# Two tail norms with tokens on partitions, imaginary sums of the spectra on GpSimd, and new orders of issue

### What does this kernel compute?

```python
x = x + ln(linear_attention_6_layers(ln(x)))          # each layer: attention and a leaky-relu MLP of 4*128
x = x + ln(spiking(ln(x)))                             # COUNT norm
# state space block
u = ln(x) @ Win.T + bin_                               # STATES_IN norm, projection, bias
y = irfft(rfft(u, 2L) * rfft(k, 2L))[:L] + u * Dp      # k depends on the weights alone
x = x + ln(y @ Wout.T + bout)                          # STATES_OUT norm
# gated block
xn = ln(x)                                             # SHIFT norm, then mixed with the token before
out = sigmoid(xr @ W_r) * (relu(xk @ W_k)**2 @ W_v)
x = x + ln(out)                                        # GATED norm: the last one
```

### What was edited?

Three things are changed in the tail, and the orders of all four engines are new.

1. The norm of the state projection's input (`STATES_IN`): the projection takes the raw stream; the variance is taken with the squares as the weights and one column of 1/128 as the moving side, so that it lies with tokens on partitions, one number for each; logarithm and exponential are then of 128x2; VectorE scales and adds the bias in one instruction for each tile of 128 tokens.
2. The last norm: the centring product is turned so that tokens lie on partitions, VectorE takes its statistics (`bn_stats`, `bn_aggr`), ScalarE the root of 128x2, and VectorE scales and adds to the stream. The stream is transposed earlier, behind the `SHIFT` norm's product and ahead of `gate`, and copied by ScalarE behind the last `gate_sigmoid`.
3. The imaginary sum of each pair of spectra goes from VectorE to GpSimd; `inverse` waits for both.

The `GATED` norm's functions and `state_normal` are gone. In the layers no work is added or taken, but the places of many `kernel_slice`, `powers`, `exponents`, `hidden_bias_product` and folds among the rest are new, and a few functions of the two halves have changed places; `fold_first(5)` is now GpSimd's last piece in the layers.

```diff
+            def blocks(row, g):
+                return row.rearrange("p (n b c) -> p b n c", n=2, c=P)[:, g]
...
             def tail_variance(k, h):
                 pe.wait_ge(s["t_sq"], norm(k, h))
+                if k == STATES_IN:
+                    for n, j in enumerate(tiles_of(h)):
+                        last = mm(A[h][:, n:n + 1], tile(SQ[k % 2], j), MEAN[:, 0:1])
+                    last.then_inc(s["t_var"], 1)
+                    return
...
             def project_in(h):
-                pe.wait_ge(s["xn3"], h + 1)
+                pe.wait_ge(s["x2"], h + 1)
                 for n, j in enumerate(tiles_of(h)):
-                    last = mm(tile(B[h], n), tile(XN3, j), WINT)
+                    last = mm(tile(B[h], n), tile(X2C, j), WINT)
...
             def inverse(blk):
                 pe.wait_ge(s["spectra"], blk % 2 + 1)
+                pe.wait_ge(s["imaginary"], blk % 2 + 1)
...
             def gated_centre(h):
                 pe.wait_ge(s["gv"], h + 1)
-                mm(left(B[h]), CENT, half(GV, h)).then_inc(s["gc_ps"], 1)
+                for n, j in enumerate(tiles_of(h)):
+                    last = mm(tile(B[h], n), tile(GV, j), CENT)
+                last.then_inc(s["gc_ps"], 1)
 
             def last_turn(h):
-                pe.wait_ge(s["xf"], h + 1)
-                transposes(left(A[h]), half(XF, h)).then_inc(s["xf_T"], 1)
+                pe.wait_ge(s["x3"], h + 1)
+                pe.wait_ge(s["pr"], 2)
+                transposes(half(pPREP, h), half(X3C, h)).then_inc(s["x3_T"], 1)
...
-            tail_variance(COUNT, 1); spectrum(3); spectrum(4); tail_variance(STATES_IN, 0)
-            tail_variance(STATES_IN, 1); spectrum(5); spectrum(6); project_in(0); project_in(1); spectrum(7)
-            spectrum(8); output_offset(); transform(0); transform(1); inverse(2); inverse(0); inverse(3); inverse(1)
-            warm(6); project_out(0); project_out(1); tail_variance(STATES_OUT, 0); tail_variance(STATES_OUT, 1)
-            warm(7); tail_variance(SHIFT, 0); tail_variance(SHIFT, 1); warm(1); warm(1); warm(1); gate(0); key(0)
-            key(1); gate(1); value(0); value(1); gated_centre(0); gated_centre(1); tail_variance(GATED, 0)
-            tail_variance(GATED, 1); warm(4); warm(1); last_turn(0); last_turn(1)
+            tail_variance(COUNT, 1); spectrum(3); spectrum(4); project_in(0); spectrum(5); tail_variance(STATES_IN, 0)
+            tail_variance(STATES_IN, 1); project_in(1); spectrum(6); spectrum(7); spectrum(8); output_offset()
+            transform(0); transform(1); inverse(2); inverse(0); inverse(3); inverse(1); warm(6); project_out(0)
+            project_out(1); tail_variance(STATES_OUT, 0); tail_variance(STATES_OUT, 1); warm(7)
+            tail_variance(SHIFT, 0); warm(1); warm(1); tail_variance(SHIFT, 1); last_turn(0); last_turn(1); gate(0)
+            key(0); key(1); gate(1); value(0); value(1); gated_centre(0); warm(1); gated_centre(1); warm(4); warm(1)
...
+            def imaginary(g):
+                pool.wait_ge(s["pr"], g + 1)
+                im = blocks(YF[:, SEQ:2 * SEQ], g)
+                tt(im, im, blocks(PR, g), ALU.add).then_inc(s["imaginary"], 1)
...
+                if k == STATES_IN:
+                    a = slice(2 * h, 2 * h + 2)
+                    activation(ULV[:, a], A[h][:, 0:2], ACT.Ln, bias=eps[:, 0:1]).then_inc(s["t_lv"], 1)
+                    act.wait_ge(s["t_lv"], norm(k, h))
+                    activation(URS[:, a], ULV[:, a], ACT.Exp, scale=power).then_inc(s["t_rs"], 1)
+                    return
...
             def last_copy(h):
-                act.wait_ge(s["xf_T"], h + 1)
-                for n, j in enumerate(tiles_of(h)):
-                    last = activation(tile(OUT, j), tile(A[h], n), ACT.Identity, bias=IMV[:, 2 * j:2 * j + 1])
-                last.then_inc(s["done"], 1)
+                act.wait_ge(s["x3_T"], HALVES)
+                for j in tiles_of(h):
+                    last = activation(tile(X3T, j), tile(pPREP, j), ACT.Identity, bias=IMV[:, 2 * j:2 * j + 1])
+                last.then_inc(s["x3_tm"], 1)
+
+            def output_root(h):
+                act.wait_ge(s["g_var"], h + 1)
+                a = slice(2 * h, 2 * h + 2)
+                var = GMV[:, 4 * h:4 * h + 4].rearrange("p (j t) -> p j t", t=2)[:, :, 1]
+                activation(ILV[:, a], var, ACT.Ln, bias=EPSC[:, 0:1]).then_inc(s["g_rs"], 1)
+                act.wait_ge(s["g_rs"], 2 * h + 1)
+                activation(IRS[:, a], ILV[:, a], ACT.Exp, scale=-0.5).then_inc(s["g_rs"], 1)
...
-            def state_normal(h):
-                dve.wait_ge(s["t_rs"], norm(STATES_IN, h))
-                tt(half(XN3, h), half(X2C, h), half(RS[STATES_IN % 2], h), ALU.mult).then_inc(s["xn3"], 1)
-
             def input_bias(h):
                 dve.wait_ge(s["u_ps"], h + 1)
-                tt(tiles(half(U, h)), tiles(left(B[h])), BIN[:, :].unsqueeze(1).broadcast_to([P, TILES // 2, P]),
-                   ALU.add).then_inc(s["u_sum"], 1)
+                dve.wait_ge(s["t_rs"], norm(STATES_IN, h))
+                for n, j in enumerate(tiles_of(h)):
+                    last = stt(out=tile(U, j), in0=tile(B[h], n), scalar=URS[:, j:j + 1], in1=BIN[:, :], op0=ALU.mult, op1=ALU.add)
+                last.then_inc(s["u_sum"], 1)
...
             def spectra(g):
                 dve.wait_ge(s["pr"], g + 1)
-                re, im = blocks(YF[:, 0:SEQ], g), blocks(YF[:, SEQ:2 * SEQ], g)
-                tt(re, re, blocks(PI, g), ALU.subtract)
-                tt(im, im, blocks(PR, g), ALU.add).then_inc(s["spectra"], 1)
+                re = blocks(YF[:, 0:SEQ], g)
+                tt(re, re, blocks(PI, g), ALU.subtract).then_inc(s["spectra"], 1)
...
+            def output_stats(h):
+                dve.wait_ge(s["gc_ps"], h + 1)
+                for n, j in enumerate(tiles_of(h)):
+                    last = nc.vector.bn_stats(IST[:, 6 * j:6 * j + 6], tile(B[h], n))
+                part_done(last)
+                for j in tiles_of(h):
+                    last = nc.vector.bn_aggr(GMV[:, 2 * j:2 * j + 2], IST[:, 6 * j:6 * j + 6])
+                last.then_inc(s["g_var"], 1)
+
+            def output_sum(h):
+                dve.wait_ge(s["g_rs"], 2 * h + 2)
+                dve.wait_ge(s["x3_tm"], h + 1)
+                for n, j in enumerate(tiles_of(h)):
+                    last = stt(out=tile(OUT, j), in0=tile(B[h], n), scalar=IRS[:, j:j + 1], in1=tile(X3T, j), op0=ALU.mult, op1=ALU.add)
+                last.then_inc(s["done"], 1)
```

More of the change, by code:

```diff
@@ L211, in build @@
             "p_part v_part "
-            "t_sq t_var t_lv t_rs x1 fh_ps f_relu fh fy_ps ym spk cnt_ps x2 xn3 u_ps u_sum bands f_ps pr spectra inv_ps "
-            "second back_even back o_ps x3 mixed xp k2_ps k2_relu k_sq g2_ps g_exp g_ln g_sig v2_ps gv gc_ps xf xf_T done stored").split()
+            "t_sq t_var t_lv t_rs x1 fh_ps f_relu fh fy_ps ym spk cnt_ps x2 u_ps u_sum bands f_ps pr spectra imaginary inv_ps "
+            "second back_even back o_ps x3 mixed xp k2_ps k2_relu k_sq g2_ps g_exp g_ln g_sig v2_ps gv gc_ps x3_T x3_tm g_var g_rs done stored").split()
         s = {name: ctx.enter_context(nc.semaphore(name)) for name in names}
@@ L217, in build @@
         s["attn_in"] = ctx.enter_context(nc.semaphore("attn_in"))
-        LEFT, SPIKING, COUNT, STATES_IN, STATES_OUT, SHIFT, GATED = range(7)
+        LEFT, SPIKING, COUNT, STATES_IN, STATES_OUT, SHIFT = range(6)
         def tail_bank(k):
-            return C if k in (COUNT, STATES_OUT, GATED) else A
+            return C if k in (COUNT, STATES_OUT) else A
         def norm(k, h):
@@ L505, in _ @@
[L505 to L509, removed]
@@ L515, in _ @@
[L515 to L519, removed]
@@ L520, in _ @@
[L520 to L524, removed]
@@ L530, in _ @@
[L530 to L534, removed]
@@ L535, in _ @@
[L535 to L544, removed]
@@ new lines, in _ @@
+            input_centred_turn(0); input_centred_turn(1); attend(0); hidden_bias_product(2, 0)
+            hidden_bias_product(2, 1); hidden(0, 0); queries_turn(1); variance2(0); hidden(0, 1); attend(1)
+            hidden(0, 2); hidden(0, 3); hidden(1, 0); hidden(1, 2); variance2(1); hidden(1, 1); hidden(1, 3)
+            second(0, 0); second(0, 1); second(0, 2); second(0, 3); second(1, 0); second(1, 1); second(1, 2)
+            variance1(2); second(1, 3); keys(2); hidden_bias_product(2, 2); keys(3); variance1(3); kernel_slice(0)
@@ new lines, in _ @@
+            kernel_slice(1); hidden_bias_product(2, 3); queries(2); values(2); weights_turn(2); output_bias(2)
+            context(2); weights_turn(3); values(3); kernel_slice(2); queries(3); context(3); merge(2)
+            hidden_bias_product(3, 0); queries_turn(2); merge(3); hidden_bias_product(3, 1); hidden_bias_product(3, 2)
+            hidden_bias_product(3, 3); attend(2); kernel_slice(3); kernel_slice(4); output_bias(3); hidden(2, 0)
```

(99 more changed lines are left out.)

89 lines of the change are left out of this document (14 added, 75 removed).

### What does the profiler show before the change?

One profiled execution on the slowest core, in us unless ns is written; L12 is line 12 of the kernel. 1 busy time (PEld: TensorE's weight loads), 2 busy tenths in 40 slices (PEclk: granted clock), 3 DMA queues, 4 the chain that ended last, 5 costly groups with the idle time before them and its releaser, 6 DMA issues.

```text
span 173.4 us, 2935 instructions; the slowest of 8 cores (172.1 to 173.4 us)
## 1 busy us (share of the span) xinstructions
PE 163.1 (94%) x945; PEld 134.5 (78%) x947; DVE 103.1 (59%) x328; ACT 116.3 (67%) x321; POOL 52.0 (30%) x98
## 2 busy tenths in 40 slices
PE   7999899999999999999999999999999789888982
PEld 2479687998889888998899889978787578643840
DVE  0749858885558464754468274848768467744232
ACT  2277599847968697858778497679694850128672
POOL 2019894439966960650022102400000000000000
PEclk9999999999999999999999999999999999999999
DMA  4899998000000000000000000000000000000002
GB/s 151 171 307 317 354 361 317 30 2 4 0 0 0 4 2 0 2 4 0 0 0 0 4 0 0 0 4 2 2 0 0 0 4 0 0 0 0 0 4 60
DMA packets 2691, 9.12 MB, mean 53 GB/s; under 512 B 242, under 2 KB 1651, under 8 KB 2548
## 3 DMA queue, kind: packets, MB, share of 16 engines
q1 hardware_dynamic: 2530, 8.67, 15.9%
q10 hardware_dynamic: 146, 0.27, 0.4%
HBM read 8.67 MB, written 0.26 MB: 51 GB/s over the span
## 4 chain that ended last, share of the span: by engine, by line
PE 83%; DVE 8%; ACT 6%; issue 1%; ACTq 0%
PE PS L251 79%; PE PS L255 4%; ACT LV L661 1%; ACT RS L661 1%; ACT SQ L661 1%; ACT E L661 1%; DVE KN L1070 1%; DVE KN L1068 1%; DVE XS L992 1%; DVE QD L1073 0%; DVE VS L1073 0%; DVE E L1120 0%; DVE E L1111 0%; DVE E L1114 0%; ACT QE L661 0%
## 5 line engine op out<-in xcount | busy, mean ns | idle before, releaser
L251 PE MATMUL PS<-SQ,MEAN 128*128 128x256 f32 x76 | 23.7, 398 | 1.8 <-ACT SQ L661 1.6
L251 PE MATMUL PS<-XS,W1F 128*128 128x256 f32 x96 | 24.5, 382 | 0.8 <-DVE XS L992 0.8
L251 PE MATMUL PS<-HL,LAYER 128*128 128x256 f32 x96 | 22.5, 380 | 0.0
L251 PEld LDWEIGHTS PS<-XS,W1F 128*128 128x128 f32 x96 | 17.3, 190 | 4.1 <-issue 1.5
L251 PEld LDWEIGHTS PS<-HL,LAYER 128*128 128x128 f32 x96 | 17.9, 189 | 3.0 <-ACT HL L661 0.3
L661 ACT ACTIVATE LV<-PS,EPSC 128x256 f32<-128x256 f32 x36 | 16.8, 468 | 4.0 <-PE PS L251 3.8
L251 PEld LDWEIGHTS PS<-CE,E 128*128 128x128 f32 x128 | 18.1, 192 | 0.6
L251 PEld LDWEIGHTS PS<-SQ,MEAN 128*128 128x128 f32 x76 | 12.8, 189 | 7.1 <-ACT SQ L661 5.8
L606 POOL TENSOR_SCALAR XA<-XN,LAYER 128x256 f32<-128x256 f32 x12 | 6.7, 556 | 38.9 <-DVE XN L944 38.9
L251 PE MATMUL PS<-CE,E 128*128 128x8 f32 x128 | 16.8, 235 | 0.0
L661 ACT ACTIVATE RS<-LV 128x256 f32<-128x256 f32 x38 | 15.8, 417 | 1.2
(11 more groups left out here) (188 smaller groups left out, 342.6 us busy)
## 6 DMA issues: line engine op xcount, KB each, us to landing
LAYER<-in_layers SPq DMA_DIRECT2D x5, 770.0 KB, 13.6
LATE<-in_tail SPq DMA_DIRECT2D x1, 3137.5 KB, 23.5
LAYER<-in_layers SPq DMA_DIRECT2D x1, 576.0 KB, 7.5
XIN<-in_x SPq DMA_DIRECT2D x2, 128.0 KB, 3.6
CONST<-in_early ACTq DMA_DIRECT2D x1, 256.0 KB, 3.5
out<-QE SPq DMA_DIRECT2D x2, 128.0 KB, 1.9
LAYER<-in_layers SPq DMA_DIRECT2D x1, 194.0 KB, 3.8
STATE<-in_ssm SPq DMA_DIRECT2D x1, 128.0 KB
```

Source lines behind the costliest of these rows:

```text
L251: return nc.tensor.matmul(o, l, r, start=start, stop=stop, skip_group_check=True)
```

### How long did it take before?

| | |
|---|---|
| time, median of 3 | 174.82 us (174.78 to 175.17) |
| profiled execution | 175.2 us, span of its slowest core 173.4 us |
| granted TensorE clock | 1.00 of full speed |
| busy, share of the span | TensorE 94%, ScalarE 67%, VectorE 59%, GpSimd 30% |
| TensorE busy, 60 to 100 us | 40.00 of 40 us |
| TensorE busy, 100 to 136 us | 35.60 of 36 us |
| TensorE busy, 136 to 142, 142 to 150 us | 5.04 of 6, 6.55 of 8 us |
| TensorE busy, 163 to 174 us | 6.56 of 11 us |
| chain that ended last | TensorE 83%, VectorE 8%, ScalarE 6% of the span |

### What was expected?

TensorE was taken to bound the layers, the chain between engines the tail. Savings of 1.6 (projection's norm), 0 (imaginary sums) and 2.3 us (last norm) took 3.9 off 174.8, giving 170.9; predicted 171.0 us, range 170.0 to 172.3.

### Faster or slower?

The edit cost 11.4% of the run time.

The changed kernel took 194.88 us (median of 4, 194.80 to 194.92) against 174.99 us for the kernel before (174.78 to 175.17): ratio 1.114, 95% interval 1.111 to 1.117. That is slower by a ninth, where 171.0 us was forecast.

The account below looks back on a forecast made before the run.

Parts of the forecast that it names:

- The step that failed: In the six layers: TensorE is busy without a gap, new orders change no work there; 0, half a microsecond either way.
- The strongest rival in the prediction: At each layer's edges: TensorE waits for moved slices and folds, 0.8 us a layer, ending near 175.6 us; slower: chance 0.03.
- The norm of the projection's input: In the tail: U ready near 140.2 us, transform held to about 141.9 us instead of 143.5 us; saves 1.6 us.
- The imaginary sums: In the tail: four inverse products run in one 4.1 us piece, so only the first sum counts; 0 us.
- The last norm: At the tail's end: old chain of 5.0 us shortened, ending near 168.9 us instead of 171.2 us; saves 2.3 us.

### Why was the prediction wrong?

The main cause of the measured 194.88 us is TensorE's granted clock. At 29 us of the span it fell from 1.00 to 0.81 on six of eight cores and stayed there to about 188 us, but for a short stretch at 0.50 on five of them; those cores took 191.3 to 192.6 us, and the two that kept 1.00 took 170.0 and 170.3 us in the same execution. On two later occasions, on two different chips, the same kernel kept 1.00 on all cores and took 173.26 and 173.14 us, faster than the kernel before (ratio 0.989 both times). So the fall cost 21.6 us (194.88 less 173.26), and the change itself, at full clock, gains 2 us.

What tips the clock is open. It is not the kernel alone, since the changed kernel fell in five of five recorded executions on the first occasion and in none of eight later. It is not the new orders or the new tail alone: the kernel before fell in one of the 34 executions taken beside the experiments, and the changed tail on the old layer orders in one of nine. One suspect was weakened: GpSimd's added work beneath layer 0's second product, at 26 to 28 us. With that work moved into the kernel before, no core fell in ten executions; without it, moved out of the changed kernel, a pair of cores still fell in one of four. Whether the change makes the fall likelier is open. On the first occasion the changed kernel fell in five of five executions, while four of the kernel before took 174.78 to 175.17 us and so did not fall: that speaks for a part of the change in it. But the record does not say which chip or chips that was, and on no later chip did the changed kernel fall, so it was not seen twice.

The Trainium skill describes a limit that fits in "TensorE: Matmul & The Clock Gate", section "Seeing it yourself": a peak-current limiter that takes the clock to 13/16, or 1.95 GHz, and holds it while the load lasts. The level agrees with the trace (13/16 is 0.8125, the rows say 0.81), and so does the hold of 158 us in the main. That the fall is this limiter is not shown: no run measured a current. The page has it act on a whole die (four cores); here the trace differs, as cores 4 and 5 kept 1.00 while 6 and 7 of the same die fell, and the measurement decides: the fall came by pairs of cores (0 and 1, 2 and 3, 4 and 5, 6 and 7).

Point by point:

- **The step that failed** was the first: TensorE bounds the six layers, the new orders add no work there, and so the layers were put down for nothing, with half a microsecond either way. From 29 us on the lowered clock made the kernel 21.6 us longer. The step rested on a TensorE that is always busy, at the clock of the kernel before. Just because TensorE is busy all the time there, its clock is the time: at 0.81 a core issued 106 matmuls from 60 to 80 us and its neighbour at 1.00 issued 125. A fall was neither in the sum nor among the rivals, nor in the range of 170.0 to 172.3 us. At full clock the kernel would still have missed that range, at 173.1 to 173.3 us.
- **The same step failed once more at full clock.** The new orders of TensorE, ScalarE and GpSimd in the layers, with the old tail, made the kernel 1.1 us slower (176.34 against 175.21 us). The loss lies at the very start: the first product of layer 0's attention output (`attend`) began at 19.1 to 19.4 us (median of the cores) in place of 18.0. TensorE waits there up to 1.2 us for GpSimd's affine, the scaling of layer 0's normed input. That wait is a part of it, not all, and GpSimd's order is not to blame alone: with it put back, the kernel was 0.5 us slower still (173.77 against 173.26 us). Which order costs what was not taken apart further. The strongest rival in the prediction had the mechanism, work placed where TensorE waits for it, but put it at 0.8 us for each of six layers (4.8 us on top of 170.9 make 175.7; it wrote 175.6); about 1 us was paid once, at the start, and the six layers behind it changed by 0.1 us.
- **The norm of the projection's input**: 1.6 us forecast, 1.0 measured. The mechanism was right, and the mis-sized term is the last one: the copies of the kernel's spectra and the product that gives the output's offset were said to hold the transform until 3.4 us behind the second half's square, without terms for it, and they held it for 3.97 us. The scaled input was ready after 2.06 us, where 1.7 was forecast; the forecast's own terms, with both halves' roots in a row, add up to 1.95. The one-column variance products of the two halves take 0.95 us together, with eight loads of the squares as weights beside them, and the four scale-and-add instructions 1.13 us.
- **The imaginary sums**: 0 was forecast and 0.02 us measured from the transform's start to the first sum behind the inverse products. But not for the reason given, that the four inverse products run in one piece and only the first sum counts. That piece of 4.1 us held a wait: the second pair's weight loads stood idle for 0.53 us until VectorE's second sum was done. Now GpSimd's first sum takes 0.96 us (VectorE's 0.42) and TensorE waits 0.86 us for it (0.52 before), so the inverse begins 0.34 us later after the transform; VectorE, rid of the sum, starts its next products sooner, and the idle time ahead of the second pair shrinks to 0.20 us. The two cancel, which is luck.
- **The last norm**: 2.3 us forecast, 2.25 us measured, by the terms named: two halves of statistics near 0.8 us each, a root of 0.5, the last scale-and-add of about 0.65.
- **The sum at full clock**: in the cores' medians the tail gives 3.3 us and the start takes 1.1 us; the slowest core's span is 2.4 us shorter (173.3 and 170.9 us). Another 0.4 us is lost outside it: the device time is 1.8 us above that span in the kernel before (175.1 us) and 2.2 us in the changed one (173.1 us). It comes with the tail: with the changed tail alone it is 2.2 us too, with the new layer orders alone 1.8 to 2.0 us in five of seven executions. What in the tail does it is not shown. That leaves 2 us, where 3.9 was forecast: half.

### What carries over to other kernels?

Where TensorE is never idle, the time hangs on its granted clock, and a gain of one or two per cent is small beside a fall to 0.81, which made this kernel longer by an eighth (194.88 against 173.26 us): look at the clock and span of every core before any other row, and measure on more than one occasion before a kernel is called slower or faster. Change orders and operations apart: here the changed tail alone gives 1.65%, and the new orders that came with it take a third of that back, at the very start. A product with one moving column is not short when its stationary side has to be loaded for it: eight of them, each with its own 128x128 weights, took 0.95 us.

### What did the runs show of the hardware?

- The clock went down by pairs of cores (0 and 1, 2 and 3, and so on). The pair 6 and 7 could fall alone, or 0 to 3 and 6 and 7 with 4 and 5 untouched. In the six cores that fell in the traced execution it fell at 28.9 to 29.5 us of the core's span, within 0.7 us of the same place in the program, where layer 0's second product ends.
- It came back before the kernel ended: on the six cores it rose from 0.81 to 1.00 between 187 and 189 us (core 0 at 187.7 us), in the last part of the tail, while TensorE still ran its short products and zeros. On five of the six cores there was also a stretch of 3.4 us at 0.50, the 1.2 GHz level, in layer 1 (on core 0 from 39.1 us), after TensorE had waited 0.51 us for VectorE and run small products; core 7 had the same wait and no such stretch.
- GpSimd's sum of 128x256 took 0.96 us, its scale of the queries, also two inputs and 128x256, 0.62 us (mean of 12); the second input of the scale is a row of 16 numbers for each partition, repeated. It runs beside VectorE's subtraction of two SBUF operands, which still takes 0.43 us. The Trainium skill's "GPSIMD Engine Reference", section "1. Specifications", states that GpSimd's SBUF interfaces are shared with VectorE and that there is contention with VectorE instructions of two SBUF inputs. The extra 0.34 us is in line with it, but the two also read different operands, and no run took the subtraction away to show which it is.
